# Edge groups of 256 slots instead of 512, with the aggregate built by an accumulating DMA

### Which function is being tuned?

```python
# first network, three layers
deg = segment_sum(ones_like(dst), dst, num_segments=n)
inv_deg = (1.0 / clip(deg, 1.0))[:, None]
neigh = segment_sum(h[src], dst, num_segments=n) * inv_deg
h = h @ Ws_self[l] + neigh @ Ws_neigh[l] + bs[l]      # relu but for the last
...
x = layernorm(x + h)
# second network: idx_i = src, idx_j = dst
sj, vj = xs[idx_j], xv[idx_j]
W = (softplus_(f_ij @ Wf1 + bf1) @ Wf2 + bf2) * rcut_ij[:, None]
m_s, m_v = s2 * W[:, :2*F], v2 * W[:, 2*F:4*F]        # 2F + 6F = 8 x 128 sums
agg = segment_sum([m_s, m_v, ...], idx_i, num_segments=n)
S, V = agg[:, :2*F] @ W1_s, agg[:, 2*F:8*F] @ W1_v    # softplus, W2, layernorm(x + .)
```

### Which lines change?

A group has 256 slots (2 tiles), so 92 groups make 184 tiles. In the edge stage the loop still goes over 4 tiles at a time (46 turns), with two groups in each. The finished sums of a group are copied from PSUM to SBUF by ScalarE, and a DMA issued by GpSimd adds them to the aggregate. In the counting stage all one-hots of src rows are made by VectorE, and the identity matmuls and stores go slice by slice (512, 512, 256 columns). The degrees come from 30 matmuls with ones as the stationary operand and the count matrix as the moving one; VectorE then takes their diagonal blocks.

```diff
-    gt = 4
+    gt = 2
     gsz = gt * P
     groups = (n_edges + nb * (gsz - 1)) // gsz
-    groups += 1 - groups % 2
+    groups += groups % 2
...
+            def add_sums(g, u):
+                n = 2 * g + u
+                b = block_of(nc.gpsimd, two, n, u == 1)
+                pool.wait_ge(s["sums_taken"], n + 1)
+                atleast(pool, s["agg_added"], 16 * n)
+                pool.sem_inc(s["turns"], 1)
+                pool.dma_start(agg[:, bass.ds(b * NA, NA)], sums_sb[:, u, :], accum_op=ALU.add).then_inc(s["agg_added"], 16)
...
             def store_counts(g, h, counts):
...
-                act.activation(counts[:, bass.ds(b * NP, NP)], psf[:, 1536 * h:1536 * h + NP], ACT.Copy
-                               ).then_inc(s["counts_stored"], 1)
-
-            def own_rows(g, h):
...
+                for i, (a, z) in enumerate(COUNT_SLICES):
+                    act.wait_ge(s["group_summed"], NS * g + i + 1)
+                    act.sem_inc(s["act_turns"], 1)
+                    act.activation(counts[:, bass.ds(b * NP + a, z - a)], psf[:, 1536 * h + a:1536 * h + z], ACT.Copy
+                                   ).then_inc(s["counts_stored"], 1)
...
+            def take_sums(g, u):
+                n = 2 * g + u
+                act.wait_ge(s["edges_summed"], GT * n + GT)
+                atleast(act, s["agg_added"], 16 * (n - 1))
+                act.activation(sums_sb[:, u, :], psf[:, (4 + 2 * u) * 512:(6 + 2 * u) * 512], ACT.Copy
+                               ).then_inc(s["sums_taken"], 1)
...
                 begin_dot(g, h, 2)
                 direct(g, h, 1)
+                if not (isinstance(g, int) and g == 0):
+                    take_sums(g - 1, 1)
...
                     begin_dot(g + 1, 1 - h, 1)
+                take_sums(g, 0)
...
             def one_hots(g, h):
...
-                    if k < 2:
-                        v.tensor_scalar(oh_own[:, h, k, :], iota_n[:, 0:P], own1[:, bass.ds(t, 1)], None,
-                                        ALU.is_equal).then_inc(s["one_hots"], 1)
+                    v.tensor_scalar(oh_dst[:, h, k, :], iota_n[:, :], dst1[:, bass.ds(t, 1)], None,
+                                    ALU.is_equal).then_inc(s["one_hots"], 1)
...
-            def add_sums(g, h):
-                dve.wait_ge(s["edges_summed"], GT * (g + 1))
-                atleast(dve, s["agg_added"], g)
-                b = block_of(v, two, g, h == 1)
-                a = agg[:, bass.ds(b * NA, NA)]
-                v.tensor_tensor(a, a, psf[:, (4 + 2 * h) * 512:(6 + 2 * h) * 512], ALU.add).then_inc(s["agg_added"], 1)
...
+            def count_degrees(counts, all_ones_):
+
+                for a, z in COUNT_SLICES:
+                    for j in range(NB):
+                        last = mm(psf[:, a:z], all_ones_, counts[:, j, a:z], start=(j == 0), stop=(j == NB - 1))
+                last.then_inc(s["deg_summed"], 1)
...
-                            if degrees and part == 0:
-                                mm(ps[:, bank - 1, 2 * b:2 * b + 2], AT_r[:, j, b * P:(b + 1) * P], ones_r[:, :],
-                                   start=(j == 0), stop=(j == NB - 1))
...
-                first, last_k = k == 0, k == GT - 1
-                bank = 4 + 2 * h
+                first, last_k = k % GT == 0, k % GT == GT - 1
+                if first:
+                    atleast(pe, s["sums_taken"], 2 * g + k // GT - 1)
+                bank = 4 + 2 * (k // GT)
...
-            pe.wait_ge(s["agg_added"], G)
+            pe.wait_ge(s["agg_added"], 16 * G)
```

More of the change, by code:

```diff
@@ L44, in over_groups @@
 def over_groups(engine, groups, body):
+    assert groups % 2 == 0 and groups >= 6
     body(0, 0)
     body(1, 1)
-    with engine.Fori(0, (groups - 5) // 2, 1) as i:
+    with engine.Fori(0, (groups - 4) // 2, 1) as i:
         body(2 * i + 2, 0)
         body(2 * i + 3, 1)
-    body(groups - 3, 0)
-    body(groups - 2, 1)
-    body(groups - 1, 0)
+    body(groups - 2, 0)
+    body(groups - 1, 1)
 def gnn_resnorm(nc, x, src, dst, edge_f, edge_r, edge_w, ws_self, ws_neigh, bs,
@@ L64, in gnn_resnorm @@
     T = G * GT
+    KT = 2 * GT
+    SG = T // KT
+    SSZ = KT * P
     NP = NB * P
@@ L68, in gnn_resnorm @@
     SLICES = [(s, min(s + 512, NP)) for s in range(0, NP, 512)]
-    assert C == P and D == 4 * P and ET % NB == 0 and GSZ == 1 << SH and LAYERS == 3 and 2 * T <= 512
+    assert C == P and D == 4 * P and ET % NB == 0 and GSZ == 1 << SH and KT == 4 and LAYERS == 3 and 2 * T <= 512
     CT = ET // NB
@@ L107, in gnn_resnorm @@
         ident_r = sb("ident_r", [P, P], F32R)
-        ones_r = sb("ones_r", [P, 2], F32R)
+        ones_r = sb("ones_r", [P, P], F32R)
         half = sb("half", [P, 1])
@@ L122, in gnn_resnorm @@
         rstd = sb("rstd", [P, 3, NB])
-        gather_idx = sb("gather_idx", [P, 2, GT], I32)
+        gather_idx = sb("gather_idx", [P, 2, KT], I32)
         small = sb("small", [P, 10, NB])
@@ L194, in gnn_resnorm @@
         o += 2 * PER_BATCH * P
-        PAD_PARTS = 12
+        PAD_PARTS = 8
         assert T % PAD_PARTS == 0
@@ L201, in gnn_resnorm @@
         DEAD_BLOCKS = (head_end - R_AT) // (4 * NP)
[L204 to L207, removed]
+        oh_dst = at(R_WS, "oh_dst", [P, 2, GT, NP], BF16)
+        oh_own = at(R_WS + 4 * GT * NP, "oh_own", [P, 2, GT, P], BF16)
         COUNT_SLICES = [(a, min(a + 512, NP)) for a in range(0, NP, 512)]
+        NS = len(COUNT_SLICES)
         X = at(R_WN, "X", [P, NB, D])
@@ L229, in gnn_resnorm @@
         wf1_part = at(o + 5120, "wf1_part", [P, 2, P], F32R)
-        rows = at(R_WS, "rows", [P, 2, GT, D])
+        rows = at(R_WS, "rows", [P, 2, KT, D])
         o = R_HT
[L232 to L239, removed]
+        hid = at(o, "hid", [P, 2, 2, SSZ], F32R)
+        o += 16 * SSZ
+        h_full = at(o, "h_full", [P, SSZ])[:, :]
+        o += 4 * SSZ
+        f_t = at(o, "f_t", [P, SSZ], F32R)[:, :]
+        o += 4 * SSZ
+        h_exp, h_ln = (at(o + 4 * SSZ * i, f"hid_{i}", [P, SSZ])[:, :] for i in range(2))
+        o += 8 * SSZ
         h_abs = x_in[:, :, 3 * P:]
[L242 to L245, removed]
+        rec_f = at(o, "rec_f", [P, KT, 4, 32])
+        o += 4 * KT * P
+        rec_hi = at(o, "rec_hi", [P, KT, NF], F32R)
+        o += -(-4 * KT * NF // 64) * 64
         assert o <= R_HT + 4 * K * NP
@@ L253, in gnn_resnorm @@
         assert o <= R_G
+        sums_sb = at(R_G + 4 * T * REC, "sums_sb", [P, 2, NA])
+        assert 4 * T * REC + 8 * NA <= 8 * NB * D
         half_agg = NB * NA // 2
@@ L276, in gnn_resnorm @@
             "hid_abs", "hid_exp", "hid_ln", "hid_done", "w_ready", "msg_ready", "dot_step", "dot_begun", "act_turns", "hid_full", "hid_hi", "rec_hi",
-            "va_ready", "edges_summed", "agg_added", "agg_zeroed", "filter_prep", "idx_copied",
+            "va_ready", "edges_summed", "agg_added", "sums_taken", "agg_zeroed", "filter_prep", "idx_copied",
             "agg_turned", "agg_copied", "s_ready", "s_step", "v_copied", "sv_ready", "o_ready",
             "z_step", "out_ready", "written")}
-        gathered = [[sem(f"gathered_{h}_{k}") for k in range(GT)] for h in range(2)]
+        gathered = [[sem(f"gathered_{h}_{k}") for k in range(KT)] for h in range(2)]
         block = ctx.enter_context(nc.Block())
@@ L457, in gather @@
                 ).then_inc(gathered[h][k], 16)
+            two = {}
+            def add_sums(g, u):
[5 more added lines that the diff above has]
+                pool.dma_start(agg[:, bass.ds(b * NA, NA)], sums_sb[:, u, :], accum_op=ALU.add).then_inc(s["agg_added"], 16)
             def edge_group(g, h):
-                left = G - 1 - g if isinstance(g, int) else G
+                left = SG - 1 - g if isinstance(g, int) else SG
                 if left >= 1:
                     copy_index(g + 1, 1 - h)
-                for k in range(GT):
+                for k in range(KT):
+                    if k == 2 and not (isinstance(g, int) and g == 0):
+                        add_sums(g - 1, 1)
                     if left >= 1:
@@ L473, in edge_group @@
                         split_hidden(g + 1, 1 - h)
+                add_sums(g, 0)
             def split_features(g):
                 pool.tensor_tensor(rec_f[:, :, 2:4, 0:NF],
[L477 to L478 removed]
+                                   rec[:, bass.ds(g * KT * REC, KT * REC)].rearrange("p (k u c) -> p k u c", u=1, c=REC)
+                                   [:, :, :, 0:NF].to_broadcast([P, KT, 2, NF]),
                                    rec_hi[:, :, :].rearrange("p k (u c) -> p k u c", u=1).bitcast(F32)
[L480 removed]
+                                   .to_broadcast([P, KT, 2, NF]), ALU.subtract).then_inc(s["staged_f"], 1)
             def split_hidden(g, h):
@@ L498, in _ @@
             split_hidden(0, 0)
-            over_groups(pool, G, edge_group)
+            pool.wait_ge(s["agg_zeroed"], 2)
+            over_groups(pool, SG, edge_group)
+            add_sums(SG - 1, 1)
         @block.scalar
@@ L601, in store_counts @@
```

(81 more changed lines are left out.)

31 lines of the change are left out of this document (12 added, 19 removed).

### What did one profiled run look like?

One profiled execution on the slowest core, in us unless ns is written; L12 is line 12 of the kernel. 1 busy time (PEld: TensorE's weight loads), 2 busy tenths in 40 slices (PEclk: granted clock), 3 DMA queues, 4 the chain that ended last, 5 costly groups with the idle time before them and its releaser, 6 DMA issues.

```text
span 1264.0 us, 20923 instructions
## 1 busy us (share of the span) xinstructions
PE 1159.4 (92%) x4726; PEld 745.4 (59%) x4727; DVE 958.2 (76%) x2397; ACT 700.8 (55%) x1681; POOL 526.2 (42%) x547
## 2 busy tenths in 40 slices
PE   1898888888999999999699999999999999999985
PEld 0565544544787787788655555555555555555564
DVE  9999977777433223234589999999999999999935
ACT  4455467777322112200567777777777777777644
POOL 2677788884000000000255555555555555555400
PEclk9998989999999999999889999999999999999988
DMA  7221111110101000010633233332323332323302
GB/s 258 66 47 34 12 12 11 11 11 7 35 2 42 34 2 25 18 34 16 230 110 94 89 89 93 100 99 90 91 86 99 100 98 86 92 90 100 83 1 82
DMA packets 38717, 84.59 MB, mean 67 GB/s; under 512 B 9037, under 2 KB 15509, under 8 KB 38413
## 3 DMA queue, kind: packets, MB, share of 16 engines
q0 software_dynamic: 21760, 56.41, 16.3%
q1 hardware_dynamic: 16906, 27.50, 6.3%
HBM read 72.45 MB, written 11.24 MB: 66 GB/s over the span
## 4 chain that ended last, share of the span: by engine, by line
PE 84%; DVE 10%; issue 2%; ACT 1%; POOL 0%; DMA 0%; DVEq 0%; ACTq 0%
PE ps L1375 14%; PE ps L1376 14%; PE ps L1288 12%; PE ps L1362 11%; PE ps L1252 9%; PE ps L1181 9%; DVE spread L894 5%; PE ps L1360 4%; PE ps L1257 2%; PE ps L1200 2%; PE ps L1346 2%; PE ps L1172 1%; PE ps L1354 1%; PE ps L1417 1%; DVE lo_hot L891 1%
## 5 line engine op out<-in xcount | busy, mean ns | idle before, releaser
L454 POOL DMA_INDIRECT rows<-node_rows,gather_idx x204 | 198.7, 974 | 83.1 <-POOL gather_idx L449 38.6
L1362 PE MATMUL ps<-WF,hid 128*128 128x512 f32 x612 | 215.3, 460 | 0.0
L1376 PE MATMUL ps<-msg,hot 128*128 128x512 f32 x408 | 208.3, 592 | 0.0
L1375 PE MATMUL ps<-msg,hot 128*128 128x512 f32 x408 | 208.1, 591 | 0.0
L726 ACT ACTIVATE msg<-msg,rec 128x128 f32<-128x128 f32 x612 | 198.2, 387 | 8.3 <-DVE msg L1079 8.2
L1288 PE MATMUL ps<-GN,AT_r 128*128 128x512 f32 x600 | 153.5, 406 | 3.4 <-DVE GN L877 3.4
L1362 PEld LDWEIGHTS ps<-WF,hid 128*128 128x128 f32 x612 | 117.7, 192 | 48.5 <-issue 33.8
L953 DVE TENSOR_SCALAR oh_dst<-iota_n,dst 128x1280 bf16<-128x1280 int16 x204 | 118.9, 603 | 35.6 <-PE ps L1257 35.5
L1252 PE MATMUL ps<-oh_dst,oh_own 128*128 128x512 bf16 (+1 forms) x612 | 121.4, 349 | 21.2 <-issue 14.1
L1376 PEld LDWEIGHTS ps<-msg,hot 128*128 128x128 f32 x408 | 77.2, 189 | 97.8 <-issue 97.8
L440 POOL DMA_INDIRECT edge_slots<-erec_b,row_i x96 | 122.7, 1278 | 29.3 <-issue 29.3
(11 more groups left out here) (214 smaller groups left out, 2040.3 us busy)
## 6 DMA issues: line engine op xcount, KB each, us to landing
x_in<-in_x SPq DMA_DIRECT2D x18, 256.0 KB, 3.9
edge_slots<-pads SPq DMA_DIRECT2D x12, 272.0 KB, 7.0
rec<-edge_slots SPq DMA_DIRECT2D x1, 3264.0 KB, 10.4
rows<-node_rows,gather_idx POOLq DMA_INDIRECT x204, 3.4
raw<-in_L_gnn_Ws_neigh SPq DMA_DIRECT2D x3, 1024.0 KB, 6.5
node_rows<-TAB SPq DMA_DIRECT2D x10, 256.0 KB, 2.6
out<-X SPq DMA_DIRECT2D x9, 256.0 KB
raw<-in_L_gnn_Ws_self SPq DMA_DIRECT2D x2, 1024.0 KB, 5.1
```

The lines of the kernel that those rows point to most:

```text
L454: pool.indirect_dma_start(out=rows[:, h, k, :], out_offset=None, in_=table[:, :], in_offset=bass.IndirectOffsetOnAxis(ap=gather_idx[:, h, ...
L1362: last = mm(ps[:, 2 + k % 2, :], hid[:, h, h_part, k * P:(k + 1) * P], WF[:, w_part, :, :], start=False, stop=(j == 2))
L1375: mm(ps[:, bank, :], own, msg[:, k, M_SA:M_SA + 4, :], start=first, stop=last_k)
L1376: mm(ps[:, bank + 1, :], own, msg[:, k, M_SA + 4:M_ALL, :], start=first, stop=last_k).then_inc(s["edges_summed"], 1)
```

### How long did it take before?

| | |
|---|---|
| median of 3 runs | 1265.78 us (1262.58 to 1267.08) |
| the profiled execution | 1265.78 us, span 1264.0 us |
| PE busy | 1159.4 us, 92% |
| DVE busy | 958.2 us, 76% |
| ACT busy | 700.8 us, 55% |
| POOL busy | 526.2 us, 42% |
| chain of waits, by engine | PE 84%, DVE 10%, issue 2%, ACT 1% |
| count stores by ScalarE start | from 167.3 to 326.1 us |
| sums matmuls of the edge stage start | from 643.9 to 1208.7 us |

### What did the forecast say?

TensorE was taken to bound the edge stage, busy for all 510 us of the window. Terms -56 + 9 (edge stage) + 24 (counting) - 7 (head) - 2 (degrees) + 6 (end) = -26 us gave 1240 us, range 1213 to 1292.

### Faster or slower?

The edit cost 2.0% of the run time.

The kernel after the change takes 1290.13 us (median of 4 runs, 1288.56 to 1290.93) against 1265.74 us before: 1.0195 times as long, with a 95% interval of 1.0174 to 1.0216. It is slower by 24 us, about 2%.

What follows compares the result with a forecast made beforehand.

Steps and rivals of the forecast that it cites:

- The counting stage: One-hots and counts: a group of two tiles takes 2.0 us, 92 groups 184 us against 160, so +24 us.
- The danger named, the adding DMA: Edge stage: if each accumulating DMA takes 6.5 us, not 5, the stage takes 598 us instead of 525, kernel near 1313.
- The edge stage: Sums matmuls: 20 padding tiles fewer at 2.8 us, -56 us; 9 us given back for waits from a nearly full ScalarE.
- The end: Last group's sums reach the aggregate by a copy and two DMAs instead of one VectorE add: +6 us.
- The head: Spread rows shrink from 204 to 184 values, some 20 ns less on each of 340 instructions: -7 us.
- The degrees: Computing the degrees costs about the same either way: -2 us.

Runs made afterwards that it cites:

- the run with no wait for the last store: Kernel after, block index fixed, eight groups a turn, groups alternating between blocks 0 and 1, TensorE waiting only for stores of two groups before: 1228.03 us.

### Why was the prediction wrong?

It forecast 1240 us and a faster kernel; the kernel became slower, 1290 us. That this still lies within its range of 1213 to 1292 us is due to the range's width and not to its account. The main cause is the counting stage, which grew by 60.4 us (158.8 to 219.2) where the prediction had +24.

- **The counting stage, +24 us forecast, +60.4 measured: the step that failed.** The prediction took 2.0 us for a group of two tiles. It summed VectorE's durations to 1.8 us, held VectorE for nearly full, as it had read the kernel before, and put the cost of a loop turn at nothing. Both were wrong. The durations were right (605 and 289 ns), but they overlap: VectorE was busy 1.43 us a group, and its one-hots lay ready 1.5 to 2.1 us before use (2.3 to 2.7 us in the kernel before). TensorE and the count stores that it waits for set the pace, with a cost per turn of the loop that no busy time holds: a load of the block index (307 ns), register work, a branch (218 ns), and addresses computed for every use of the index. With the index fixed at 0 the stage took 167.4 us, 51.8 less; the same edit in the kernel before took away only 20.5 us, as its loop has 23 turns and not 44. Hence 51.8 - 20.5 = 31 us of the growth are the index. The other 29 us, from 138.3 to 167.4 us with the index fixed in both kernels, fit this sum: 41 more groups at the 0.7 us that stand between two groups' count matmuls (+29), a hole of 0.28 us that is left at the end of each of 44 turns and that the kernel before, with the same edit, does not have (+12), less 20 tiles of 0.52 us (-10). That sum of 31 is worked out from the traces' cycles. Only its second term has a run beside it: with eight groups to a turn, 33 turns fewer, the stage took 9.6 us less.
- **The danger named, the adding DMA.** The prediction feared a landing of 6.5 us each; it lands in 4.7 us, near the 5 us that it took for fair, and the transfers did not fill the stage. What the adding DMA did cost came through the wait for the one before: with it left out the kernel took 1266.74 us, 24 less. The price put on this danger has a slip besides: it sets 598 us against 525 for the stage, where the prediction's own terms give 565 - 47 = 518.
- **The edge stage, -56 + 9 = -47 us forecast, -32.8 measured.** The 20 tiles at 2.77 us were worth 55 us. What came back is 22 us, not 9, and for the most part not through a full ScalarE: without the adding DMA the stage took 14.8 us less with every copy still there. GpSimd waits for the landing of the previous DMA, and its later instructions, one of which TensorE needs, wait with it. Letting each DMA wait only for the one two before gave 11.2 us back with the same traffic. The other 7 us have no cause shown. Here the direction was right and the size of the wait was not.
- **The end, +6 us forecast, +10.3 measured.** When the last sums matmul starts, at 1223.1 us, the adding DMAs have fallen behind: one is still on its way and two more follow it, up to 1236.4 us. Without them the end is 12.3 us shorter.
- **The head, -7 us forecast, -6.2 measured** to the first count store. The agreement has luck in it. A width of 184 for 204 values would, in proportion, take 38 ns off 392, and not the 20 that the prediction says; the mean fell by 12, to 380 ns. The busy time of these 340 instructions, in which overlaps count once, fell from 103.3 to 97.0 us.
- **The degrees, -2 us forecast, -7.0 measured** for the stretch of the layers that they lie in; no run took the degrees alone.

The sum of the forecast terms was -26 us; had the counting stage been +60 and the others as forecast, it would have read +10. The misses of the edge stage (+14), of the end (+4), of the head (+1) and of the degrees (-5) make up the rest.

The Trainium skill, page "DMA: Bandwidth & Descriptors", section "Rules for kernel authors", says that an accumulating DMA has to wait for the semaphore of an earlier one to the same bytes. That is the wait that the traces show (68 of 460 us on GpSimd); no run here took it away while the bytes were the same.

### What carries over to other kernels?

Before making the unit of a loop smaller, price what comes once per turn and per unit on the engine that sets the pace: the gap from the last instruction of one turn to the first of the next, read from the timeline, not from busy times. Do not add up durations of one engine's neighbouring instructions before the timeline has shown that they don't overlap. A named releaser is only a candidate; compare when the data was made with when it was used. A transfer that must wait for its predecessor belongs where nothing urgent stands behind it in the same engine's order: 4.7 us of landing fit into the 5.8 us that a group took, and the wait still reached TensorE.

### What did the runs show of the hardware?

- An index loaded from SBUF into a register cost 0.89 us (kernel before) and 1.18 us (kernel after) per loop turn in which TensorE and ScalarE used it; the load itself is 307 ns on TensorE.
- The branch at the end of a turn takes 218 ns on TensorE but 45 on ScalarE and 56 on VectorE. It showed as a hole of 0.28 us between TensorE's weight loads where the sequencer came to it last, behind waits for each slice's store; with the index fixed in the kernel before, where it was run before the turn's last weight loads began, there was no hole.
- VectorE's 1,280-column one-hot takes 605 ns on average where its median is 549; in the run with no wait for the last store the mean itself was 548 ns. What lengthened single ones was not tried.
- Neighbouring VectorE instructions overlap by 0.08 to 0.09 us in the timeline: a one-hot of 0.25 us from 253.09 and the next one from 253.26.
- A DMA that adds 512 KB from SBUF into SBUF landed in 4.7 us (median), no later and no sooner in the run where two could be under way. With the gathers it took the share of the DMA engines from 0.31 to 0.76, and the gathers' landing went from 3.4 to 4.2 us; with the adding DMA left out they were 0.32 and 3.4 us.
